# A four-layer graph network: the edge map moved ahead of the sum over destinations, segment matrices kept in memory, unit vectors made in setup

**Profiler page.** The page is one execution under the profiler, slowest core; times in us unless marked ns, Lnnn a source line. Parts: engine busy times, 40 slices in busy tenths (PEclk is TensorE's granted clock), DMA queues, the critical chain, the costliest instruction groups (busy, mean ns, idle before and its releaser), DMA issues. The chain is left out here.

```text
span 8813.9 us, 175198 instructions
## 1 busy us (share of the span) xinstructions
PE 6655.4 (76%) x40416; PEld 5781.5 (66%) x40416; DVE 6208.1 (70%) x20178; ACT 4069.2 (46%) x9706; POOL 5003.5 (57%) x4620
## 2 busy tenths in 40 slices
PE   3667777777566777778999666899756579999555
PEld 3556665665555666667888566788755568888554
DVE  5856776667666888786665677566588866765787
ACT  2444444444223444444444677444366644443444
POOL 5866666666444444454554777455466643333777
PEclk9977777777557888899999888999888889999566
DMA  6732222222673333333444666444455544433555
GB/s 178 235 118 68 71 71 69 66 70 73 199 206 113 101 100 103 97 106 103 126 127 118 184 203 207 114 122 124 117 170 172 171 121 113 114 113 103 159 164 159
DMA packets 910327, 1133.85 MB, mean 129 GB/s; under 512 B 458417, under 2 KB 546423, under 8 KB 910033
## 3 DMA queue, kind: packets, MB, share of 16 engines
q1 hardware_dynamic: 728080, 827.75, 29.9%
q0 software_dynamic: 182144, 304.94, 14.3%
HBM read 664.82 MB, written 471.67 MB: 129 GB/s over the span
## 5 line engine op out<-in xcount | busy, mean ns | idle before, releaser
L454 POOL DMA_INDIRECT erow<-e_rows,edge_idx x1176 | 1199.3, 1020 | 1333.9 <-issue 1258.3
L675 POOL DMA_INDIRECT agg<-seg_rows,node_idx x1568 | 1540.6, 983 | 699.0 <-issue 508.4
L724 POOL TENSOR_TENSOR stats<-stats,power 128x8 f32<-128x8 f32 (+1 forms) x588 | 753.1, 1281 | 766.8 <-DVE stats L712 375.0
L403 PE MATMUL banks<-w_all,xt 128*128 128x128 f32 (+1 forms) x2352 | 547.6, 369 | 717.8 <-issue 198.9
L489 PEld LDWEIGHTS banks<-seg,mid 128*128 128x128 f32 x7840 | 939.3, 194 | 66.1 <-ACT mid_t L537 39.2
L489 PE MATMUL banks<-seg,mid 128*128 128x128 f32 x7840 | 955.0, 278 | 36.4 <-ACT mid_t L537 28.4
L403 PEld LDWEIGHTS banks<-w_all,xt 128*128 128x128 f32 x2352 | 429.0, 247 | 806.7 <-issue 783.7
L537 ACT ACTIVATE mid_t<-banks 128x512 f32<-128x512 f32 x980 | 535.6, 603 | 422.0 <-PE banks L489 392.1
L612 POOL DMA_INDIRECT row_of_dram<-where x392 | 434.5, 1108 | 398.3 <-DMA where<-place_dram 301.4
L406 PE MATMUL banks<-w_all,xt 128*128 128x128 f32 x3528 | 652.2, 336 | 0.0
L406 PEld LDWEIGHTS banks<-w_all,xt 128*128 128x128 f32 x3528 | 614.0, 252 | 0.0
(11 more groups left out here) (273 smaller groups left out, 18436.2 us busy)
## 6 DMA issues: line engine op xcount, KB each, us to landing
x_rows<-xo SPq DMA_DIRECT2D x294, 324.0 KB
xin<-x_rows SPq DMA_DIRECT2D x294, 324.0 KB
e_rows<-ets SPq DMA_DIRECT2D x294, 322.0 KB
dst_row<-in_dst_flat SPq DMA_DIRECT2D x294, 256.0 KB
xin<-in_x SPq DMA_DIRECT2D x196, 324.0 KB
seg_rows<-res SPq DMA_DIRECT2D x196, 322.0 KB
seg_rows<-res SPq DMA_DIRECT2D x98, 384.0 KB
seg_rows<-res SPq DMA_DIRECT2D x98, 338.0 KB
```

Source lines behind the costliest of these rows:

```text
L403: pe.matmul(flat[:, to + k * cols:to + (k + 1) * cols], of[:, k * P:(k + 1) * P], W(w_s), start=True, stop=True)
L454: pool.indirect_dma_start(erow[s.quad][:, t, 0:EROW], None, table, bass.IndirectOffsetOnAxis(idx[s.slot][:, t:t + 1], 0),).then_inc(rows_i ...
L675: pool.indirect_dma_start(agg[s.quad][:, t, 0:SUM_COLS[layer]], None, seg_rows[layer], bass.IndirectOffsetOnAxis(node_idx[s.slot][:, t, 0: ...
L724: pool.tensor_tensor(st[:, at + n:at + 2 * n], st[:, at:at + n], power[:, 0:n], ALU.pow) \
```

**Old kernel.**

- median of 3 runs: 8,832.07 us
- profiled execution, its own time: 8,815.78 us
- its span in the trace: 8,813.9 us
- TensorE busy: 6,655.4 us (76%)
- VectorE busy: 6,208.1 us (70%)
- GpSimd busy: 5,003.5 us (57%)
- ScalarE busy: 4,069.2 us (46%)
- mean granted TensorE clock: 0.837 of full speed
- DMA: 1,133.85 MB, 129 GB/s

**Computes.**

```python
h = silu(edge_scalars @ Wfc1); w = h @ Wfc2            # weights per edge: w0, w1 (64), w2, w3 (32)
e0, e1 = f0[edge_src], f1[edge_src]                    # gathered rows: 64 scalars, 32 x 3
mid0 = w0 * e0 * sh0
mid1 = w3 * einsum('eum,em->eu', e1, sh1)
mid2 = w1[:, :, None] * e0[:, :, None] * sh1[:, None, :]      # outer product, 64 x 3
mid3 = w2[:, :, None] * e1 * sh0[:, :, None]
scal = concat(smean(mid0), smean(mid1))                # mean over the edges of a destination
vec = concat(smean(mid2), smean(mid3))
alpha, out_s, out_v = scal @ Wa, scal @ Wl2_s, einsum('num,uv->nvm', vec, Wl2_v)
```

**Patch.** In the edge layers each chunk's messages are turned by TensorE (transposes), copied out by ScalarE, multiplied by the linear map edge by edge, copied into `rows`, completed by VectorE (`spread_outer` makes the outer product with the edge's vector after the map), and only then summed with the segment matrix as weights. Layer 1 stores the segment matrix in memory, layers 2 and 3 load it. Row numbers are loaded three chunks ahead, into four buffers. The product for the radial weights is cut into halves of 64 rows. In the logits stage the unit vectors come from memory, where setup has put them, `mid_t` has two buffers, and the order of steps on TensorE, ScalarE and VectorE is another. The roots of node_pre and of node layer 1 go from GpSimd to ScalarE (square root) and VectorE (reciprocal); in node layers 2 and 3 they come one chunk later.

```diff
 # edge_layer, sync engine
+    load_ids(s): after pre_step of chunk s.g - 3: edge_idx -> ids[s.quad]
-    load_dst_row in every layer, attr from [(t p) c] rows of 24 bytes
+    load_dst_row only if makes_segs; attr4 from [P, tiles * 6], 96 bytes a row
+    store_segs (layer 1): segs[s.quad] -> segs_dram     load_segs (layers 2, 3): segs_dram -> segs[s.quad]
+    pipeline: (load_ids, 0), (load_edges, 1), (store_segs, 4) or (load_segs, 3), (store_sums, 6)
 # tensor engine
-    last = pe.matmul(psum[:, 2 + k, 0:2 * w_cols], hid_p[:, k * P:(k + 1) * P], W(f"fc2_{layer}"), ...)
+    for h in range(2):
+        last = pe.matmul(psum[:, 2 + h, k * w_cols:(k + 1) * w_cols],
+                         hid_p[h * 64:(h + 1) * 64, k * P:(k + 1) * P],
+                         W(f"fc2_{layer}", (h * 64, h * 64 + 64), (h * w_cols, h * w_cols + w_cols)), ...)
-    for k in range(parts):          # sums: 3 parts, 4 in layer 3
-        for t in range(TILES):
-            last = pe.matmul(psum[:, SEG[k], t * P:(t + 1) * P],
-                             mid[s.slot][:, t, k * P:(k + 1) * P], seg[s.slot][:, t, :], ...)
-    pe.matmul(post[:, t, 0:v_at + 96], mid_t[s.slot][:, 0, cut], W(f"pa{layer}"), ...)
-    pe.matmul(post[:, t, v_at:v_at + 96], mid_t[s.slot][:, 1, cut], W(f"pb{layer}"), ...)
-    if crossed: pe.matmul(post[:, t, v_at:v_at + 96], mid_t[s.slot][:, 3, cut], W("pd3"), ...)
-    last = pe.matmul(post[:, t, v_at + 32:v_at + 96], mid_t[s.slot][:, 2, cut], W(f"pc{layer}"), ...)
-    pipeline(pe, chunks, [(hidden, 0), (sums, 2), (weights, 0), (second, 3)])
+    last = pe.transpose(psum[0:n, b, t * P:(t + 1) * P], mid[s.slot][:, t, k * P:k * P + n], ident)
+                                    # turn_part: 2 parts, 3 in layer 3
+    if crossed: pe.matmul(to[:, t, v_at:cols], mid_t[0:96, 2, cut], W("lc3"), ...)
+    pe.matmul(to[:, t, 0:v_at + C1], mid_t[:, 0, cut], W(f"la{layer}"), ...)
+    last = pe.matmul(to[:, t, v_at + C1:cols + C1], mid_t[:, 1, cut], W(f"lb{layer}"), ...)
+    last = pe.matmul(tiled(6, cols)[:, t], segs[s.quad][:, t, :], rows[s.slot][:, t, 0:cols], ...)
+    pipeline: (hidden, 0), (turn_part 0, 2), (turn_part 1, 2), (sums, 4), (weights, 0), [(turn_part 2, 2)], (linear, 2)
 # vector engine
-    segment_matrix in every layer; outer product [P, TILES, 3, 64] in messages
+    segment matrix if makes_segs
+    spread_outer: spread_o = rows[:, :, cols:] x attr [P, TILES, 3, 32]; rows[vec] += spread_o
-    pipeline(dve, chunks, [(message, 1), (prepare, 0)])
+    pipeline(dve, chunks, [(message, 1), (spread_outer, 3), (prepare, 0)])
 # edge_logits
-    var2: squares, sums and roots of the vectors too; ln2: unit vectors; mid_t one buffer
+    unit, unit_o loaded from unit_dram; mid_t two buffers
-    pe: (r2, 3), (r1, 1), (h1, 0), (h2, 2), (logits, 7), (messages_t, 5), variances, (values 0, 5), (weights 0, 3), (values 1, 5), (weights 1, 3)
+    pe: (values 0, 6), (r2, 3), (r1, 1), (h1, 0), (h2, 2), (values 1, 6), variances, (messages_t, 5), (weights 0, 3), (logits, 8), (weights 1, 3)
 # node_pre, node_layer 1
-    pool: root
+    act.activation(..., ACT.Sqrt); dve.reciprocal(...)
 # setup
+    load all vectors, square, sum, square root, reciprocal, multiply; store unit_dram
```

More of the change, by code:

```diff
@@ L414, in edge_layer @@
             table, scalars = e_rows[layer], inp[f"scal_e{layer}"]
-            steps = 10 + 4 * crossed
-            SEG = (4, 5, 0, 4)
+            steps = 9 + 4 * crossed
+            cols, row_steps = v_at + 96, 2
+            makes_segs = layer == 1
+            pre_steps = 1 + makes_segs
+            PART = ((0, P), (1, P), (0, 96))
             with ExitStack() as own, nc.Block() as block:
                 erow = [sb(f"erow_{layer}_{k}", [P, TILES, EROW + 65], own=own) for k in range(4)]
-                mid = two(f"mid_{layer}", [P, TILES, parts * P], own=own)
-                mid_t, hid_p = two(f"mid_t_{layer}", [P, parts, CHUNK], own=own), sb(f"hid_p_{layer}", [P, 2 * P], own=own)
+                mid = two(f"mid_{layer}", [P, TILES, 256 + 96 * crossed], own=own)
+                mid_t, hid_p = sb(f"turned_{layer}", [P, parts, CHUNK], own=own), sb(f"hid_p_{layer}", [P, 2 * P], own=own)
+                segs = [sb(f"segs_{layer}_{k}", [P, TILES, P], own=own) for k in range(4)]
+                rows, spread_o = two(f"rows_{layer}", [P, TILES, cols + C1], own=own), sb(f"spread_o_{layer}", [P, TILES, 3, C1], own=own)
@@ L421, in edge_layer, with load_ids @@
                 res = two(f"res_{layer}", [P, TILES, SUM_COLS[layer]], own=own)
+                ids = [sb(f"ids_{layer}_{k}", [P, 2 * TILES], I32, own=own) for k in range(4)]
                 @block.sync
                 def _(sp):
-                    def load_edges(s):
[L426 to L431, removed]
+                    def load_ids(s):
+                        precompute(sp, pre_step.after((s.g - 3) * pre_steps))
+                        sp.wait_ge(ready.sem, 1)
+                        sp.wait_ge(pre_step.sem, pre_step.after((s.g - 3) * pre_steps))
+                        sp.dma_start(ids[s.quad][:], inp["edge_idx"][bass.ds(s.g, 1)].rearrange("o p t -> (o p) t")) \
+                            .then_inc(ids_in[s.quad].sem, 16)
+                    def load_edges(s):
+                        precompute(sp, hid_mm.after(s.g - 1), pre_step.after((s.g - 1) * pre_steps))
@@ L443, in _ @@
+                    pipeline(sp, chunks, [(load_ids, 0), (load_edges, 1), move_segs,
+                                          (lambda s: store_sums(sp, s, s.g, layer, res), 6)])
+                    if makes_segs:
+                        for k in range(4):
+                            sp.wait_ge(segs_out[k].sem, segs_out[k].after(of_quad[k]))
                     for k in range(2):
@@ L463, in hidden, with turn_part @@
                     def hidden(s):
-                        precompute(pe, edge_in[s.slot].after(s.half + 1), hid_sb.after(s.g))
+                        precompute(pe, scal_in[s.slot].after(s.half + 1), hid_sb.after(s.g), part_sb.after(parts * (s.g - 3) + 2))
                         pe.wait_ge(ready.sem, 1)
-                        pe.wait_ge(edge_in[s.slot].sem, edge_in[s.slot].after(s.half + 1))
+                        pe.wait_ge(scal_in[s.slot].sem, scal_in[s.slot].after(s.half + 1))
                         pe.wait_ge(hid_sb.sem, hid_sb.after(s.g))
+                        pe.wait_ge(part_sb.sem, part_sb.after(parts * (s.g - 3) + 2))
                         pe.matmul(bank(1, P, 2 * P), W(f"fc1_{layer}"), scal_e[s.slot][:, :],
                                   start=True, stop=True).then_inc(hid_mm.sem, 1)
+                    def turn_part(s, k):
+                        b, n = PART[k]
+                        if k == 0:
+                            pe.wait_ge(mid_step.sem, mid_step.after((s.g + 1) * steps))
+                            pe.wait_ge(part_sb.sem, part_sb.after(parts * s.g))
+                        elif k == 1:
+                            pe.wait_ge(hid_sb.sem, hid_sb.after(ahead(s.g, 3, chunks)))
+                        else:
+                            pe.wait_ge(part_sb.sem, part_sb.after(parts * s.g + 1))
+                        for t in range(TILES):
+                            last = pe.transpose(psum[0:n, b, t * P:(t + 1) * P],
+                                                mid[s.slot][:, t, k * P:k * P + n], ident)
+                        last.then_inc(part_mm.sem, 1)
                     def weights(s):
@@ new lines, in sums @@
+                        if not makes_segs:
+                            precompute(pe, segs_in[s.quad].after(s.quarter + 1))
+                            pe.wait_ge(ready.sem, 1)
+                            pe.wait_ge(segs_in[s.quad].sem, segs_in[s.quad].after(s.quarter + 1))
+                        for t in range(TILES):
+                            last = pe.matmul(tiled(6, cols)[:, t], segs[s.quad][:, t, :], rows[s.slot][:, t, 0:cols],
+                                             start=True, stop=True)
@@ L499, in second, with linear @@
+                        last.then_inc(sums_mm.sem, 1)
+                    def linear(s):
+                        pe.wait_ge(part_sb.sem, part_sb.after(parts * (s.g + 1)))
+                        pe.wait_ge(linear_sb.sem, linear_sb.after(s.g))
+                        to = tiled(4, cols + C1)
                         for t in range(TILES):
                             cut = slice(t * P, (t + 1) * P)
-                            pe.matmul(post[:, t, 0:v_at + 96], mid_t[s.slot][:, 0, cut], W(f"pa{layer}"),
-                                      start=True, stop=False)
@@ L514, in _ @@
+                        last.then_inc(linear_mm.sem, 1)
+                    pipeline(pe, chunks, [
+                        (hidden, 0), (lambda s: turn_part(s, 0), 2), (lambda s: turn_part(s, 1), 2), (sums, 4), (weights, 0),
+                        *[(lambda s: turn_part(s, 2), 2)][:parts - 2], (linear, 2)])
                 @block.scalar
```

(80 more changed lines are left out.)

335 lines of the change are left out of this document (176 added, 159 removed).

**Effect.** Run time went up by 0.78%.

The kernel after takes 8,886.53 us (median of 20 runs, 8,857.3 to 8,930.9), the kernel before 8,818.47 us beside it (20 runs). The ratio is 1.0078, with a 95% interval of 1.0059 to 1.0096: slower by 0.8%, where 8,220 us was forecast.

What follows compares the result with a forecast made beforehand. TensorE was taken to bound the three edge layers. Gains of 410 us there, 140 in logits, 60 in the first node layer and 10 early, less 10 in setup, made 610 less: 8,220 us, range 7,960 to 8,480.

Steps and rivals of the forecast that it cites:

- Edge layers, -410 forecast: Three edge layers: fewer TensorE columns gain 1.5 us a chunk twice and 1.8, about 470 us, taken as 410.
- the 5.5 us of products and the 6.2 with gaps: Edge layers 1 and 2: TensorE's new time per chunk, products and eight transposes 5.5 us, with gaps 6.2, from 7.7.
- 147 each: Edge layers 1 and 2: forecast gain of 1.5 us a chunk in each, times 98.
- 176: Edge layer 3: forecast gain of 1.8 us a chunk, times 98.
- 8.2: Edge layer 3: TensorE's new time per chunk with gaps, 8.2 us, from 10.0; 7.6 without gaps.
- GpSimd needs about 5 us for four gathers, so it isn't met first: Edge layers: GpSimd's gathers, about 5 us a chunk, would not become the limit before TensorE's 6.2 us with gaps.
- Gaps may lower the clock: Edge layers: TensorE's clock may fall as in less full stages, so 410 us was taken instead of about 470.
- The way to slower that the forecast named: Edge layers: TensorE, waiting for transposes and copies, drops to the lower clock throughout, 11 us a chunk, about 9,700 us; slower 0.04.
- Node layer 1, -60 forecast: First node layer: GpSimd without the root loses about 1 us a chunk, of which 60 us may show.
- Logits stage, -140 forecast: Logits stage: second copy buffer and new order recover about 140 of TensorE's 334 us idle before the message transposes.
- The early stages: Early stages: 10 us gained.
- setup: Setup: 10 us lost.

**Why the prediction was wrong.**

Forecast were 8,220 us, 610 less than before; measured were 8,886.53, about 68 more. Two things made the difference: GpSimd's gathers hold up TensorE's signals, which took back 390 of the 404 us that the change saves in the edge layers without gathers, and a changed order of VectorE's steps cost 186 us in node layer 3.

**Edge layers, -410 forecast, -14 measured.** The costs of the work were right in layers 1 and 2: with plain loads in place of the gathers a round in layer 2 lasts 5.77 us, between the 5.5 us of products and the 6.2 with gaps that were summed. With plain loads both before and after, the change saves 404 us in the three layers. That this meets the 410 is in part luck: layers 1 and 2 save 160 and 155 us where 147 each were counted, layer 3 only 89 where 176 were; its round takes 8.9 us (871.7 / 98) and not 8.2, and TensorE waits 1.06 us of it for the copy of the third transposed part. The step that failed was "GpSimd needs about 5 us for four gathers, so it isn't met first": the gathers were priced as work of an engine with room to spare, and what they do to another engine was not looked for. While they are issued, TensorE's completion signals (the semaphore updates that tell other engines that a product is done) come late: in layer 2 48% are over 1 us late from the first of a chunk's four issues to 0.6 us after the last, and none at other times. The old order lost 47 us a layer to the gathers; other chunks' products stood in TensorE's queue (105 to 107 of 110 us busy). The new one passes each chunk to ScalarE and back within a round, and loses 256, 241 and 34 us. That the gathers are the cause is shown from both sides: without them the first two layers take 577 and 583 us instead of 833 and 824; with the gathers issued again into buffers that no computation reads, 816 and 838; with GpSimd kept busy by four powers of the same length, 576 and 583. That the late signals are the way to the loss is read from the trace: ScalarE's copy of the map's product started 0.02 us after such a signal and 3.27 us after the product, and TensorE's next transposes wait behind it. No run delays the signals without gathers. Why an indirect DMA holds TensorE's signals is not known, and issuing was not parted from the transfers it starts; DMA traffic as such isn't it, since the fast plain loads move more per microsecond (168 to 216 GB/s against 142).

**The clock.** "Gaps may lower the clock" was priced at 60 us. After an idle of 3.5 us the eight passes of the sums took 2.35 us instead of 1.26, at a granted clock of 0.5 instead of 1.0 in the records; TensorE had idled for 1.9 us when the clock fell. The mean in a stretch of layer 1 fell to 0.80, and it is 1.00 again with plain loads. So the clock amplifies the stalls and does not start them. The way to slower that the forecast named, TensorE at the low clock throughout the edge layers, 9,700 us, was met only in part, and for a cause it did not name. The Trainium skill (TensorE: Matmul & The Clock Gate, Part 1) names the same two levels, 1.2 and 2.4 GHz, and the trace agrees: 0.5 and 1.0 are the two levels in the records.

**Node layer 3, not in the sum, +186 measured.** This is the largest change of any stage and makes the sign of the result: with VectorE's old order put back in that layer alone, the layer takes 671 us instead of 845 and the kernel 8,722.76 us, 0.9908 of the kernel before. The forecast has no term for this layer; the order of VectorE's steps was not looked at. With the combination (gating, sum and statistics of a chunk) last in VectorE's round, TensorE's mix (its products for the next chunk of nodes) waits for it (4.5 us idle a round), VectorE waits for that mix (2.7 to 3.0 us), and two engines that used to overlap alternate.

**Node layer 1, -60 forecast, +47 measured.** The forecast took GpSimd, 84 of 110 us busy, for the limit. GpSimd did lose its work (60 of 110 after), and the stage grew: it was not what ended the rounds. On one chip the layer takes 716 us with its change and 649 with the old code, so the change there is a loss. Late signals may have a part (while GpSimd issues its gathers 71% of TensorE's are over 1 us late, 55% before), but this was not tested, and the cause stays open.

**Logits stage, -140 forecast, -111 measured.** The mechanism was right. TensorE's idle time before the message transposes, 334.0 us in the trace before, fell to 70.2; their group by shape in the kernel after (550 to 2070 us):

```profile
L1383 PE MATMUL banks<-w_all,mid 128*128 128x128 f32 x776 | 173.7, 378 | 70.2 <-ACT mid_t L1448 54.0 <-issue 16.2
```

Of these 264 us a part came back as waits for ScalarE's other copies, by the kernel's waits of 600 to 2070 us:

```profile
PE banks L1390 <- ACT u L1440: 118.8, 93, 2.6
PE banks L1372 <- ACT sq L1435: 77.1, 62, 5.1
...
PE banks L1399 <- ACT products L1459: 52.3, 30, 5.3
```

**The small terms.** The early stages gained 20 us in node_pre (10 forecast), setup lost 9 (10 forecast). Node layer 2 gained 28 us, from its change. node_first, whose code is the same, took 22 us more here; it varied from 1,301 to 1,365 us among the kernels after, so this is not put down to anything.

**What to carry to other kernels.**

Before a change shortens an engine's work, look at what it does to the handovers: a loop that passes each chunk from TensorE to another engine and back within one round pays for each late signal, and a loop with other chunks' products queued pays less (47 us a layer here, against 256 and 241 in layers 1 and 2). Where an engine idles for a releaser that had long been done, compare the time of the signal with the recorded end of the work, and see what else ran in that interval. An order of steps on one engine is a change of its own: follow who waits for the last step of the round, since an engine's last step and another's first can chain two engines into turns. Where the releaser that the profile names ends at varying distances from the start it is said to allow, look for another step that ends at a steady one.

**What the runs showed of the hardware.**

- While GpSimd issues indirect DMAs of 128 rows (each about 1.0 us, 0.30 us between them), TensorE's completion signals arrive late and in bursts: a median of 0.01 us after the recorded end outside, 0.81 us inside in edge layer 2, with a tenth of them over 2.7 us. VectorE's and ScalarE's signals came on time, and GpSimd's powers of 1.06 us did not hold TensorE's.
- The hold lies in the later part of the four issues, which last 4.9 us. Counted from the start of the first, in edge layer 2 (5600 to 6300 us) 4 of 107 signals of products that ended in the first 2 us came over 1 us late, and 135 of 165 of products that ended between 2.5 and 5 us. Half of these late ones arrived within 5.9 us of that start, a microsecond after the last issue had ended, and eight in ten of them between 5.77 and 5.97 us after it.
- Layer 3 of the new kernel is hardly touched (34 us): only 8% of its signals in gather periods are over 1 us late, and its clock stays at 1.00 in most of it. Few of its products with a signal end in that later part: 25 of 630 between 2.5 and 5 us (7200 to 8000 us), against 188 of 511 in layer 2. Its map's product is longer and mostly ends when the hold is nearly over. This was read from the trace and not tried.
